# Four PSUM banks for x in the first image, and the last image's tail taken apart, in a fused ViT, Mamba and MoE kernel

## The edit

In the first image, from its step 6 on, x has four PSUM banks in turn (the pair of the expert gates, not yet in use there, and the two of before), and from that point TensorE makes x two steps ahead of the scan in place of one, until two steps before the image ends. ScalarE and GpSimd scale the next group of states in the group's first step. In the end, the leftover quads of the third image (`moe[NB - 2]`) are worked off piece by piece between the parts of the last image's tail, on every engine, and no longer in one stretch; quads 13, 14 and 15 of that image have later slots, so that quad 15 falls wholly behind the steps. There `keep_clock` has 7 matmuls in place of 18, the last image's quad 0 is no longer gated ahead of the routing weights, and its first three quads have the banks in another order. The first image's first norm and the last image's last two norms scale on VectorE by mean and reciprocal root (`direct_norm`); GpSimd makes only the power there, and ScalarE has no pass. Some twenty slots move by one to six places.

```diff
-EARLY = 1
-MOE_LAST = (35, 38, 42, 47, 51, 55, 59, 63, 67, 71, 75, 79, 83, 87, 90, 93)
+EARLY = 0
+NORM_FILL = 7
+END = 4 * SLOTS
+DEEP = 12
+MOE_LAST = (35, 38, 42, 47, 51, 55, 59, 63, 67, 71, 75, 79, 83, 88, 93, 98)
...
+def x_bank(at):
+    return (at - DEEP) % 4 if DEEP <= at < 2 * STEPS else 2 + at % XS
+
+def x_taken(at):
+    back = next((n for n in range(1, min(at, 4) + 1) if x_bank(at - n) == x_bank(at)), 0)
+    return at - back + 1 if back else 0
+
+def spread_upto(v):
+    return min(v + (2 if DEEP // 2 <= v < STEPS - 2 else 1), NB * STEPS - 1)
...
         def gate_banks(mb, q):
-            return (pGG, pXX, pYY)[q % ALONE] if mb == NB - 1 else pGG
+            return (pXX, pYY, pGG)[q % ALONE] if mb == NB - 1 else pGG
...
 # TensorE, tail
                 if b == NB - 1:
-                    keep_clock(pX[1], 18)
+                    for w in moe[NB - 2]:
+                        w.upto(END + 7)
+                    keep_clock(pX[1], NORM_FILL)
...
                     for q in range(EARLY):
                         gate_up(b, q)
+                    for w in moe[NB - 2]:
+                        w.upto(END + 15)
...
 # TensorE, spread
-                if at >= XS:
-                    pe.wait_ge(s["scan_done"], at - XS + 1)
-                o, ch = pX[at % XS], slice(c * 128, (c + 1) * 128)
+                if at == DEEP:
+                    pe.wait_ge(s["gate_ready"], 1)
+                if at == DEEP + 1:
+                    pe.wait_ge(s["u_ready"], 2)
+                if x_taken(at):
+                    pe.wait_ge(s["scan_done"], x_taken(at))
+                o, ch = (pG + pX)[x_bank(at)], slice(c * 128, (c + 1) * 128)
...
 # TensorE, steps
-                    if v + 1 < NB * STEPS:
-                        spread(v + 1, 0)
+                    ahead = range(spread_upto(v - 1) + 1 if v else 1, spread_upto(v) + 1)
+                    for x in ahead[:-1]:
+                        spread(x, 0)
+                        spread(x, 1)
+                    for x in ahead[-1:]:
+                        spread(x, 0)
...
 # TensorE, end
-            last = Background(tail(NB - 1))
-            last.upto(PE_AT["out_proj"])
+            Background(tail(NB - 1)).rest()
             for w in moe[NB - 2]:
                 w.rest()
-            last.rest()
...
 # ScalarE, steps
-                    if c < 2 and G + 1 < NB * GROUPS:
+                    if b == 0 and c == 0:
+                        scale_u(G + 1, 0)
+                    if b > 0 and c < 2 and G + 1 < NB * GROUPS:
                         scale_u(G + 1, c)
+                    if b == 0 and c == 0:
+                        scale_u(G + 1, 1)
...
 # VectorE
+            def direct_norm(kind, src, dst, st, ready):
+                r = rstd[kind]
+                st.wait()
+                for t in range(2):
+                    st.done(dve.bn_stats(stats[kind][:, t, :], src[:, t, :]))
+                st.wait()
+                for t in range(2):
+                    st.done(dve.bn_aggr(mv[kind][:, t, :], stats[kind][:, t, :]))
+                st.wait()
+                settle()
+                dve.tensor_scalar(var[kind][:, :], mv[kind][:, :, 1], EPS, 1.0, ALU.add,
+                                  ALU.mult).then_inc(s[kind + "_mv"], 2)
+                if kind == "tail":
+                    moe[NB - 2].upto(END + 6)
+                dve.wait_ge(s[kind + "_rstd"], 1 if kind == "front" else NB)
+                for t in range(2):
+                    dve.tensor_scalar(dst[:, t, :], src[:, t, :], mv[kind][:, t, 0:1], r[:, t:t + 1], ALU.subtract,
+                                      ALU.mult).then_inc(s[ready], 1)
...
-                dve.tensor_tensor_scan(hs[:, v % HS, at], da[:, v % DA, at], pX[(2 * v + e) % XS][:, 0:2 * T], 0.0,
+                dve.tensor_tensor_scan(hs[:, v % HS, at], da[:, v % DA, at], (pG + pX)[x_bank(2 * v + e)][:, 0:2 * T], 0.0,
...
 # GpSimd, norm
+                if b == (0 if kind == "front" else NB - 1):
+                    pool.tensor_tensor(r[:, :], v[:, :], minus_half[:, :], ALU.pow).then_inc(s[kind + "_rstd"], 1)
+                    return
...
 # GpSimd, steps
-                    if v % NC == 1 and v // NC + 1 < NB * GROUPS:
+                    if v % NC == (0 if v < STEPS else 1) and v // NC + 1 < NB * GROUPS:
                         scale_u(v // NC + 1)
```

More of the change, by code:

```diff
@@ L45 @@
 ALONE = 3
-EARLY = 1
-MOE_STEPS = (35, 40, 48, 53, 60, 65, 71, 75, 79, 84, 89, 94, 98, 106, 112, 120)
-MOE_LAST = (35, 38, 42, 47, 51, 55, 59, 63, 67, 71, 75, 79, 83, 87, 90, 93)
+EARLY = 0
+NORM_FILL = 7
+MOE_STEPS = (35, 40, 48, 53, 60, 65, 72, 76, 80, 84, 88, 93, 97, 107, 112, 120)
+MOE_LAST = (35, 38, 42, 47, 51, 55, 59, 63, 67, 71, 75, 79, 83, 88, 93, 98)
 QUAD_AT = dict(gu0=0, gu1=1, gu2=2, tanh=4, gate=5, up=5, weigh=4, dn0=8, dn1=5, load=0)
-PE_AT = dict(y01=3, y2=5, out_proj=13, h1T=20, router=22, wT=28, embed0=34, embed1=27, hnT=40, in0=45, in1=47, in2=51,
+PE_AT = dict(y01=3, y2=5, out_proj=15, h1T=20, router=22, wT=28, embed0=34, embed1=27, hnT=40, in0=43, in1=47, in2=51,
@@ L52 @@
              in3=37, in4=57, in5=58, x_proj=62, b_proj=63, dt0=65, dt12=69, uT01=83, uT2=82)
-PE_EARLY = dict(embed0=7, embed1=10, hnT=23, in0=26, in1=24, in2=30, in3=29, in4=39, in5=41, x_proj=47, b_proj=47, dt0=53,
+PE_EARLY = dict(embed0=7, embed1=10, hnT=19, in0=26, in1=24, in2=30, in3=29, in4=39, in5=41, x_proj=47, b_proj=47, dt0=53,
                 dt12=56, uT01=77, uT2=77)
-ACT_AT = dict(y01=1, y2=3, h1=21, h1T=19, lexp=25, rwT=30, out=45, hn=39, hnT=44, z0=53, conv=57, z12=58, x_proj=65,
-              dt0=70, dt12=64, copy0=78, copy12=84, uT01=83, uT2=85)
@@ L57 @@
-ACT_EARLY = dict(hn=17, hnT=21, z0=38, conv=40, z12=49, x_proj=47, dt0=54, dt12=59, copy0=71, copy12=76, uT01=78, uT2=81)
-DVE_AT = dict(y01=5, y2=6, res=18, h1=11, logit=24, top=23, route=26, sum=36, out=35, h=36, hn=36, conv01=49, conv2=55,
+ACT_AT = dict(y01=1, y2=3, h1=21, h1T=19, lexp=25, rwT=30, out=45, hn=39, hnT=44, z0=54, conv=57, z12=58, x_proj=64,
+              dt0=70, dt12=64, copy0=76, copy12=84, uT01=82, uT2=86)
+ACT_EARLY = dict(hn=16, hnT=21, z0=38, conv=40, z12=49, x_proj=47, dt0=54, dt12=58, copy0=71, copy12=76, uT01=78, uT2=81)
@@ L59 @@
+DVE_AT = dict(y01=5, y2=6, res=18, h1=7, logit=24, top=23, route=26, sum=36, out=35, h=36, hn=35, conv01=49, conv2=55,
               z0=58, xs=62, z12=62, poly0=72, poly12=77)
[L60 to L64, removed]
+DVE_EARLY = dict(h=12, hn=13, conv01=28, conv2=38, z0=36, xs=41, z12=49, poly0=59, poly12=72)
@@ L67, in log1p_coefficients @@
+POOL_AT = dict(h1=17, hn=36, out=34)
+POOL_EARLY = dict(hn=15)
+SP_AT = dict(x=31, rw=35, out=38, c=69)
+SP_EARLY = dict(x=0, c=45)
 def log1p_coefficients():
@@ L639, in gate_main @@
                     if mb == NB - 1 and q < ALONE:
-                        pe.wait_ge(s["hm2_done"], mb * QUADS)
+                        pe.wait_ge(s["y_taken"], 3 * NB)
+                        if q == ALONE - 1:
+                            pe.wait_ge(s["hm2_done"], mb * QUADS)
                     elif mb == NB - 1:
@@ L644, in gate_main @@
                         pe.wait_ge(s["hm2_done"], qq)
+                    else:
+                        pe.wait_ge(s["scan_done"], 2 * STEPS)
                 for g in range(2):
@@ L717, in _ @@
                             w.upto(2 * v)
-                    if v + 1 < NB * STEPS:
-                        spread(v + 1, 1)
+                    for x in ahead[-1:]:
+                        spread(x, 1)
                     if v >= Y_LAG:
@@ L764, in front @@
                 yield at_act(b)["hn"] if b else 0
-                act.wait_ge(s["front_rstd"], b + 1)
                 if b > 0:
+                    act.wait_ge(s["front_rstd"], b + 1)
                     act.wait_ge(s["hnT_done"], b)
-                normalised("front", hn, h[:, p], "hn_ready")
+                    normalised("front", hn, h[:, p], "hn_ready")
                 yield at_act(b)["hnT"] if b else 0
@@ L855, in tail @@
                 yield ACT_AT["h1"]
[L856 to L859, removed]
+                if b < NB - 1:
+                    act.wait_ge(s["tail_rstd"], b + 1)
+                    if b > 1:
+                        act.wait_ge(s["sum_taken"], b - 1)
+                    normalised("tail", h1[:, p], res, "h1_ready")
                 yield ACT_AT["h1T"]
+                if b == NB - 1:
+                    moe[b - 1].upto(END + 5)
                 act.wait_ge(s["h1T_done"], b + 1)
@@ L865, in tail @@
                 yield ACT_AT["lexp"]
+                if b == NB - 1:
+                    moe[b - 1].upto(END + 11)
                 act.wait_ge(s["nmax_ready"], b + 1)
@@ L869, in tail @@
                 yield ACT_AT["rwT"]
+                if b == NB - 1:
+                    moe[b - 1].upto(END + 15)
                 act.wait_ge(s["wT_done"], b + 1)
@@ L987, in _ @@
             copy_yT(NB - 1, (2,))
+            Background(tail(NB - 1)).rest()
             moe[NB - 2].rest()
```

(33 more changed lines are left out.)

## What the kernel has to compute

```python
h = patches @ W + b                                   # [4, 192, 192]
xn = layernorm(h) * ln_w + ln_b
xc, z = split(xn @ in_proj.T)                         # 384 channels each
xs = silu(causal_conv4(xc) + conv_b)
dtp, B, C = split(xs @ x_proj.T)                      # 12, 64, 64
dt = softplus(dtp @ dt_proj.T + dt_bias);  A = -exp(A_log)
# per channel d and state n, over the 192 tokens t:
s[t] = exp(dt[t,d] * A[d,n]) * s[t-1] + dt[t,d] * B[t,n] * xs[t,d]
y[t,d] = sum_n s[t] * C[t,n] + xs[t,d] * D[d]
h = layernorm(h + h + (y * silu(z)) @ out_proj.T)
rw = top-8 of softmax(h @ router.T), normalised to sum 1
h = layernorm(h + sum_e rw[:, e] * ((silu(h @ wg[e]) * (h @ wu[e])) @ wd[e]))
```

## The kernel as it stood

| what | value |
|---|---|
| median of 3 runs | 704.2 us |
| profiled execution, its span | 705.32 us, 703.5 us |
| busy: TensorE, VectorE, ScalarE, GpSimd | 92%, 73%, 69%, 70% |
| one scan half on VectorE (384 of them) | 947 ns |
| start: the chain waits for the load of conv_b | 3.08 us to 12.15 us |
| first scan in the chain, last scan in the chain | 33.90 us, 609.97 us |
| last image alone, from the last add_y to the end | about 617.7 us to 703.5 us |
| the last norm, statistics to scaled output, in the chain | 697.55 us to 700.73 us |

### Profiler output for the unedited kernel

How to read it: one execution, slowest core, us unless ns; L and a number is a source line. 1 busy time by engine, 2 the same in 40 slices (tenths; PEclk the granted TensorE clock), 3 DMA queues, 4 the chain that set the end, 5 groups by cost and what they waited for, 6 DMA issues and landing times.

```text
span 703.5 us, 13920 instructions
## 1 busy us (share of the span) xinstructions
PE 645.5 (92%) x4748; PEld 584.1 (83%) x4748; DVE 512.2 (73%) x825; ACT 486.5 (69%) x1276; POOL 494.4 (70%) x373
## 2 busy tenths in 40 slices
PE   8879998879889998999989998999989999797996
PEld 8779887878768987899889987998879889696885
DVE  2688878979898979877888889777957777423222
ACT  1578968679999787788788896987968776011111
POOL 0068776759999885788799887888878888412222
PEclk9799999999999999999999999999999999998998
DMA  7401202111234433452254344443426554215761
GB/s 230 149 24 46 66 31 67 46 45 46 68 82 136 131 118 104 145 179 94 85 166 139 109 126 156 136 136 113 126 70 211 153 158 127 59 46 166 208 208 33
DMA packets 36655, 79.83 MB, mean 113 GB/s; under 512 B 5149, under 2 KB 15882, under 8 KB 36586
## 3 DMA queue, kind: packets, MB, share of 16 engines
q1 hardware_dynamic: 35360, 78.58, 36.7%
q10 hardware_dynamic: 1226, 0.37, 0.2%
HBM read 77.95 MB, written 0.98 MB: 112 GB/s over the span
## 4 chain that ended last, share of the span: by engine, by line
PE 69%; ACT 12%; DVE 11%; issue 5%; DMA 1%; POOL 1%; ACTq 0%; DVEq 0%; POOLq 0%
PE pM L671 11%; PE pGG L646 10%; PE pYY L608 9%; PE pXX L592 9%; PE pGG L654 6%; ACT da L892 6%; DVE hs L1169 5%; PE pYY L610 4%; PE pXX L586 4%; PE pXX L594 4%; ACT dT L905 3%; PE pXX L588 2%; PE pF L526 1%; DMA convb<-conv_b 1%; PE pXX L417 1%
## 5 line engine op out<-in xcount | busy, mean ns | idle before, releaser
L1169 DVE TENSOR_TENSOR_SCAN hs<-da,pXX 128x384 f32<-128x384 f32 x384 | 356.7, 947 | 100.8 <-PE pXX L594 72.1
L1308 POOL TENSOR_TENSOR hc<-hs,cb 128x768 f32<-128x768 f32 x192 | 349.5, 1831 | 62.1 <-DVE hs L1169 36.2
L892 ACT ACTIVATE da<-dt,aneg 128x191 f32<-128x191 f32 x768 | 280.2, 445 | 0.0
L608 PE MATMUL pYY<-idn,hc 128*128 128x128 f32 x768 | 154.4, 283 | 0.7 <-POOL hc L1308 0.6
L1320 POOL TENSOR_TENSOR hm<-hm,rwb 128x384 f32<-128x384 f32 x64 | 64.0, 1002 | 91.7 <-DVE hm L1181 87.2
L592 PE MATMUL pXX<-idn,dT 128*128 128x128 f32 x576 | 115.2, 282 | 10.9 <-DVE hs L1169 10.0
L608 PEld LDWEIGHTS pYY<-idn,hc 128*128 128x128 f32 x768 | 121.4, 200 | 1.4 <-POOL hc L1308 1.2
L905 ACT ACTIVATE dT<-uT,bt 128x384 f32<-128x384 f32 x192 | 106.8, 607 | 0.7 <-PE pXX L588 0.7
L610 PE MATMUL pYY<-idn,hc 128*128 128x128 f32 x384 | 105.2, 274 | 0.0
L646 PE MATMUL pGG<-h1T,gu_w 128*128 128x192 f32 x432 | 92.4, 341 | 12.2 <-DVE hm L1181 12.2
L671 PE MATMUL pM<-dn_w,hm 128*96 128x192 f32 x512 | 97.1, 334 | 3.7 <-issue 3.5
(11 more groups left out here) (175 smaller groups left out, 662.0 us busy)
## 6 DMA issues: line engine op xcount, KB each, us to landing
gu_w<-wgu SPq DMA_DIRECT2D x64, 384.0 KB, 3.4
cb<-c_dram SPq DMA_DIRECT2D x64, 384.0 KB, 3.8
dn_w<-wd SPq DMA_DIRECT2D x64, 192.0 KB, 2.8
rwb<-rw_dram SPq DMA_DIRECT2D x64, 192.0 KB, 3.6
xb<-x SPq DMA_DIRECT2D x4, 192.0 KB, 4.4
inw<-in_w SPq DMA_DIRECT2D x1, 576.0 KB, 5.5
out<-outb SPq DMA_DIRECT2D x4, 144.0 KB, 2.0
outw<-out_w SPq DMA_DIRECT2D x1, 288.0 KB, 8.7
```

The costliest lines, as they stand in the source:

```text
L608: pe.matmul(y_sum[c][:, 0:128], hc[:, v % HC, e, 0:TA, a], idn[:, 0:128], start=(first and a == 0), stop=(last and a == 1), is_transpose=T ...
L892: act.activation(da[:, v % DA, a * T + 1:(a + 1) * T], dt[:, b % 2, c, 1:T], ACT.Exp, scale=aneg[:, c, n:n + 1]).then_inc(s["da_ready"], 1)
L1169: dve.tensor_tensor_scan(hs[:, v % HS, at], da[:, v % DA, at], pX[(2 * v + e) % XS][:, 0:2 * T], 0.0, ALU.mult, ALU.add).then_inc(s["scan_ ...
L1308: pool.tensor_tensor(hc[:, v % HC].rearrange("p e t a -> p e a t"), hs[:, v % HS].rearrange("p (e a t) -> p e a t", e=2, a=2), cb[:, G % C ...
```

## Forecast, written ahead of the run

No engine was taken as full in the first image, where scans waited for x; at the end the chain runs through TensorE. 704.2 less 8 and less 4, rounded up, gave 693 us, range 685 to 701.

## Measured

Change in run time: -2.7%.

The changed kernel takes 685.32 us (median of 4 runs, 684.24 to 686.09) against 704.25 us beside it: a ratio of 0.9729, 95% interval 0.971 to 0.9749. The profiled execution's span went from 703.5 to 683.2 us. The gain is 18.9 us where 11.2 us was forecast, and two thirds of the forecast was placed in the first image.

The account below looks back on a forecast made before the run.

Parts of the forecast that it names:

- The first image, forecast at 8 us: First image: two steps of x in hand remove most of the scans' 14.3 us wait for x, counted as 8 us.
- is kept, since the later images follow in order: Images after the first: the 8 us gained in the first image lasts to the kernel's end.
- The end, forecast at 4 us: From the last scans on, where the chain runs through TensorE: all terms there sum to a gain of 4 us.
- the gating leaves the step loop, another 2.2 us: Last scans: quad 15's gating no longer runs inside the step loop, gaining 2.2 us.
- The fill while the last image's second norm is made: Behind the steps: seven fillers (1.6 us), quad 15's gating and one down pair (1.3 us) take about 5.0 us for 6.6.
- The last image's first gating moves into a wait and costs nothing: Last image: its first gating fills the 3.55 us in which TensorE waited for the routing weights, at no cost.
- Two small terms: End: quad 15's products ahead of the router's logits lose perhaps 0.5 us; the last norm saves under 1 us.
- The strongest way to the other side, 708 us: Earlier x only moves TensorE's waits, new slots hold up later images, both gains lost: near 708 us; slower given 0.07.

## Looking back

### Why the prediction was right in direction and too small

The measured 685.3 us lies at the very edge of the forecast range, 685 to 701 us. **The main cause of the measured gain is two waits in the last steps that the new slots of the third image's last three quads took away, and beside it the four banks for x.** With the old slots of quads 13, 14 and 15 alone put back the changed kernel took 692.84 us for 685.32, 7.5 us of the 18.9. The four banks alone on the kernel before took 698.21 us for 704.77, 6.6 us. With two banks put back the changed kernel took 691.1 us, 5.8 us more. The two act in different stretches: the depth does nothing between the eighth scan from the last and the out projection (27.1 us with and without it), and the quads' slots nothing ahead of that scan (587.3 us with the old, 587.6 with the new).

*The first image, forecast at 8 us: right in size.* The trace shows 7.4 us at that image's last scan. The forecast's reason held too, that VectorE's 14.3 us of waiting for x would largely go: 3.4 + 1.5 us of it is left, and with two banks put back it is 13.1 us again. But the gain isn't that difference. Windows of the kernel before and of the kernel after from the end of the first image's first scan to that of its last (stretch, length, busy PE, PEld, DVE, ACT, POOL, clock, DMA), before:

```profile
34.85:166.29 131.44, 116.37 (x914) 108.44 (x914) 109.20 (x152) 104.12 (x309) 96.27 (x67) 0.97 0.14 47
```

after:

```profile
34.64:158.91 124.27, 112.03 (x912) 107.33 (x913) 105.74 (x151) 102.22 (x305) 95.47 (x66) 0.97 0.15 49
```

VectorE idles 22.2 us before and 18.5 us after, 3.7 us less: in these windows the scan's wait for x fell from 18.6 to 8.8 us, but the waits of VectorE's front work rose from 0.6 to 5.8 us and those for GpSimd from 0.4 to 2.3. The other 3.5 us is busy time, since scans straight behind one another overlap in part.

*The first image's gain "is kept, since the later images follow in order": it came out so in number, but not for that reason.* In the traces 5.1 of the 7.4 us were left at the end of the second image and 4.4 at the end of the third; the last image, up to its last four steps, brought 3.0 us back. Part of that is luck. The clock of the traced execution before was at half from 515.0 to 518.4 us, which cost an estimated 1.7 us, half of that stretch, and that of the changed kernel was not. Of the eight traces three show such a fall between 509 and 523 us, with old slots and with new. What speaks for the depth is the run with the four banks alone: its trace, with no such fall, reaches the same place at 587.64 us, the changed kernel's at 587.58. So the moved slots, taken together, gain nothing up to there.

*The end, forecast at 4 us: wrong by three times; 13 us in the traces.* The step that failed is "the gating leaves the step loop, another 2.2 us". It counted what leaves the loop at its busy time, and it left out quad 13's down projection, which leaves too. What left was above all the waiting that these gatings caused: TensorE, which takes its matmuls in order, stood 1.92 and 1.90 us before the gatings of quads 14 and 15 until VectorE had made the products of the quad before; the next x stood behind the first of them, so the scan starved up to 3.4 us, and the clock fell to half for 3.4 us, which cost an estimated 1.7 us, half of that stretch. Added up from the trace, this stretch, from the eighth scan from the last to the out projection, is 1.92 + 1.90 + 1.7 of waits and clock, 2.15 for quad 15's gating and 1.3 for quad 13's down projection, 9.0 of the 9.7 us measured. The Trainium skill, "PSUM — Partial Sum Buffer", section "Engine vs sequencer instructions", says that matmuls start and complete in program order; the trace agrees: the x behind the first waiting gating came only after it, and the two scans behind that idled 1.47 and 3.36 us.

The slots say why. Before, the gatings of quads 13, 14, 15 were due at 87, 90, 93, three slots apart, and VectorE's product of a quad is due five slots after its gating. TensorE thus came to the next gating before the product that it needs was due. At 83, 88, 93 they are five apart. (Four apart, as most quads of that list are, leaves little: from 180 to 620 us TensorE waited for such products 5.0 us in the changed kernel, 6 times, 1.4 us at most, and 12.2 us before, 8 times.) With only quads 13 and 14 put back, and quad 15 outside the loop, the kernel still took 690.67 us: one wait of 1.9 us, one of 2.0 us for the late last contraction, and the half clock. So 5.35 of the 7.5 us are there with quad 15's matmuls outside the loop, and most of the cost belongs to the short gap between the slots and not to where quad 15's matmuls run.

*The fill while the last image's second norm is made, forecast at 5.0 us for 6.6: mis-sized.* It took 6.51 us, for two quads' down projections stood there and not one (2.60 us, not 1.3). That fewer fillers save time was right: 18 in place of 7 took 687.54 us, 2.2 us more.

*The last image's first gating moves into a wait and costs nothing: right.* From the routing weights' transpose to the first down projection it took 8.08 us before and 8.06 us after. What the forecast missed is the clock: behind the idle 3.55 us it had been at half from 641.3 to 648.2 us, and with the gap filled the 16 quads took 51.6 us for 54.2. With quad 0 gated early again the gap came back (3.34 us), the clock fell for 3.4 us and the quads took 53.2 us; the kernel took 686.09 us, too little beside 685.32 to be told apart by the times. By that trace the order of the gating alone is worth 1.6 of the 2.6 us; the other 1.0 us is that the fall lasted 6.8 us before and 3.4 here, and why it lasted longer stays open.

*Two small terms: right in size.* A loss of 0.5 us was said for quad 15's products ahead of the router's logits; from the router to the weights' transpose it took 0.44 us more, of which 0.18 us is that transpose at half clock. Under 1 us was said for the last norm; it and the store took 5.63 us for 6.56.

*The strongest way to the other side, 708 us,* asked for TensorE's waits to move only and for the later images to lose. The second and third images did lose, 3.0 us by the traces, but the last one brought as much back, and the gain at the end, 13 us, was far larger than that.

Added up, 6.6 us by the depth alone and 7.5 us by the quads' slots leave 4.8 us of the 18.9 for fewer fillers, the clock in the last quads and the last norm: 2.2 us by the run with eighteen fillers, 2.6 and 0.9 us by the trace. These overlap, as the quads' gating fills the place of fillers. No run put back the norms on VectorE, the order of the gate banks or the other moved slots by themselves, so their shares are not shown.

### What to carry to other kernels

Where two engines take fixed lists of work in order and each needs the other's last piece, compare the distance between two pieces on one list with the due time of what the second needs on the other list; a piece placed too close holds up everything behind it, and removing it gains that wait and not only its own busy time. Look in the chain of waits for pieces of another engine inside a stretch that should belong to one: VectorE's scan and products there, twice within 12 us, were worth more than the fillers that stood out by their size. A deeper buffer does not gain the whole wait that it takes away: here the scan's wait for x fell by 9.8 us and VectorE's idle time only by 3.7, as other waits came in its place. So look at the consumer's whole idle time and at its busy time. And follow a gain to the end of the kernel, image by image, before calling it kept.

### What the runs showed of the hardware

Scans straight behind one another overlap: two took 1.69 us from start to start, while one with idle time before it took 0.95 us alone. From the end of the first image's first scan to that of its last, VectorE's busy time for the same work was 105.7 us for 109.2.

In the kernel before, TensorE's granted clock fell to half (1.2 GHz) at 603.8 us, behind one wait of 1.92 us that ended at 602.69; the forecast had looked only at the gap of 3.55 us. Such a wait does not always do it: behind the next one, 1.90 us up to 612.10, the clock stayed whole, and with quads 13 and 14 put back alone it stayed whole behind a wait of 1.93 us up to 596.44.

In the traced executions the clock stayed whole through the 3.3 us of routing on VectorE when eighteen fillers had run ahead of it and not when seven had (half from 616.7 to 620.1 us), and the time that this saved was less than the fillers cost.
